# Eight-core LoRA, int8 matmul and residual: the start-up phase reordered, and the last two loads of w2 issued by ScalarE

## The chip, the cores and the metric

The kernel runs on all 8 cores of one Trainium2 chip, one launch; each core takes one of the eight batches (512 tokens) and holds all the weights' products of it. The metric is device microseconds (us) of the slowest core, lower is better. Engines are named as in the profile: PE (matmul), DVE (VectorE), ACT (ScalarE), POOL (GpSimd), SP (SyncE, which issues DMAs here).

## What is computed

For each batch, with T = 512 tokens, D = 2048:

```
low = x @ lora_A[label]                         # rank 32
y   = x @ W.T + (low @ lora_B.T) * 0.5          # first layer, close to f32
s_x = max|y| over a token / 127;  yq = round(y / s_x)        # int8 per token
s_w = max|W2| over a row  / 127;  wq = round(W2 / s_w)       # int8 per row
out = x + (yq @ wq.T) * s_x * s_w
```

## The kernel before

**First layer.** `w` comes in 16 blocks of 128 output columns (k = 0 to 15, 1 MB each, with 64 KB of lora_B rows beside it, read as `b_rows`). Each operand is split in a high and a low half, and three of the four products are taken: high by high, high by low, low by high. For the blocks 0 to 2 (`EARLY`) the halves are f32r, made while x arrives in pieces: `early_high`/`early_low` of x, `w_early` of w (two slots). From block 3 on they are f16 (`x_halves`, `w_halves`, three slots) after a scaling by powers of two: x by a factor per token (`x_factors`, from the sum of |x| over all features), w by one per block (`w_sum` on ACT, a reduce over partitions on POOL, `w_scales` on DVE).

**The sum of |x|.** ACT writes |x| to `x_abs` (`x_size`). PE sums it over partitions with a 128x128 matrix of ones, 16 matmuls of 512 columns (`sum_sizes`, L807 to L813), spread between the products of blocks 0 and 1. DVE makes the factor from it (`x_factors`, L545), then scales x in place in 8 pieces (`x_scale`), ACT writes the high halves (`x_high`), DVE the low ones (`x_low`).

**LoRA.** `lora_down` (PE, 32 matmuls, after DVE's `a_low`) gives `low_ps`; ACT copies it to `low_parts`; PE spreads it (`spread_low`); DVE copies it and subtracts (`stack_low`, L591), and multiplies it by x's factor later (`scale_low`). `lora_up(u)` ends each unit.

**Units on PE.** `units` are the blocks 0 to 12 with all tokens, then 13, 14, 15 for the first half of the tokens (units 13 to 15), and again for the second half (16 to 18). Four PSUM banks go round. A unit of block k waits for `w_low(k)` on DVE. ACT takes a finished unit (`take_y`), DVE keeps the running maximum (`y_largest`). In unit 16 PE transposes the maxima of the first half (`turn_tops(0)`, behind chunk 7), DVE makes the scales (`half_scales`), PE spreads them and DVE quantises (`quantise`).

**Second weights.** `w2` comes in 16 blocks (two slots). For each DVE takes the maxima (`w2_largest`, L620), POOL reduces them over partitions, DVE scales and writes int8 (`w2_scales`, L626), ACT widens them (`round_w2`). In the loop over k DVE does, in this order: `w_low(k)`, `b_low(k)`, `y_largest`, `w2_largest(k-5)`, `w_scales(k+1)`, `w2_scales(k-5)`.

**Output stage.** 16 units of 16 matmuls (`out_unit`, L886); DVE's `finish(n)` scales each and, for n of 8 or more, adds x. For n below 8 POOL adds x by an accumulating DMA (`add_x`). Output columns 1536 to 2047 (units 12 to 15) need blocks 12 to 15 of w2.

**What sets the order.** Each engine runs its list as written in the block of that engine; a wait holds all behind it. SP's list is one queue as well: `load_w(k)` waits until slot k mod 2 is free (`w_low(k-2)`, `b_low(k-2)` done), and the loads 14 and 15 of w2 stand between the stores of the output:

```
for n, (q, t) in enumerate(out_units):
    if n == 3:
        load_w2(14)
    elif n == 6:
        load_w2(15)
    if n < ADDED:
        sp.wait_ge(result_added[n], DMA)
```

Before the first data come, PE turns idle matmuls (`IDLE_TURNS`, L904).

Of the kernel before, what the change touches and what calls it, by code (L numbers as in the profile page):

```python
# [5 lines left out]
F32 = mybir.dt.float32  # L6
F32R = mybir.dt.float32r
F16 = mybir.dt.float16
BF16 = mybir.dt.bfloat16
# [39 lines left out]
def build_program(nc, T, D, R, L):  # L49
# [32 lines left out]
    IDLE_TURNS = 20  # L82
# [16 lines left out]
    with ExitStack() as ctx:  # L99
# [28 lines left out]
        a_raw = at("a_raw", [P, C * R], F32, at_w2_raw + 8 * K)  # L128
        low_parts = at("low_parts", [P, T], F32, at_w2_raw + 10 * K)
        spread = at("spread", [P, P], F32, at_w2_raw + 12 * K)  # L130
# [31 lines left out]
        sums_ps = abs_ps[1]  # L162
# [8 lines left out]
        w_part_loaded = [[sem(f"w_part_loaded{k}_{g}") for g in range(GROUPS)] for k in range(TOGETHER)]  # L171
        w_loaded = [sem(f"w_loaded{s}") for s in range(RAW_SLOTS)]
# [4 lines left out]
        x_abs_ready = sem("x_abs_ready")  # L177
        x_summed = sem("x_summed")
# [17 lines left out]
        low_spread = sem("low_spread")  # L196
        low_stack_ready = sem("low_stack_ready")
# [35 lines left out]

        def w_block(k):
            return w_raw[:, k % RAW_SLOTS, 0:ROW]

        def b_rows(k):
            return w_raw[:, k % RAW_SLOTS, ROW:ROW + P]
# [23 lines left out]
        def _(sp):  # L262
# [9 lines left out]
            def load_w(k):  # L272
                sp.wait_ge(w_low_ready, w_count(k - RAW_SLOTS))
                sp.wait_ge(b_ready, k - RAW_SLOTS + 1)
                sp.dma_start(w_raw[:, k % RAW_SLOTS, :], w[k]).then_inc(w_loaded[k % RAW_SLOTS], DMA)
# [100 lines left out]
        def _(act):  # L376
# [575 lines left out]
```

## Time and profile before

| | us |
|---|---|
| median of 3 runs | 283.55 (283.13 to 284.96) |
| the profiled execution | 285.44 |
| its span on the slowest core (3) | 283.2 |
| spans of the cores | 275.0 to 283.2 |
| PE busy, core 3 | 257.5 (91%) |
| DVE busy | 213.9 (76%) |
| ACT busy | 144.9 (51%) |

The span runs from the first to the last instruction of a core; the time of an execution holds a little around it. Busy time is a sum over stages with different limits, so the rows below are read by stretch and by engine. A line such as `73.01 2.35 DVE L582 ... [2.07 <-ACT w_halves L413]` says: start, length, engine and line, the tiles written and read, and in brackets how long the engine stood before it and what it then waited for. PE's rows show each matmul with its pipeline, so that starts and not lengths tell the pace.

### The profile page before, as it was taken

How to read it: one execution, taken by the hardware profiler on the slowest of the kernel's cores; microseconds unless marked ns; L12 is line 12 of the kernel's file. 1: busy time of each engine (PE TensorE's matmuls, PEld its weight loads, DVE VectorE, ACT ScalarE, POOL GpSimd, SP SyncE). 2: the span in 40 equal slices, each digit the busy share in tenths (PEclk: the TensorE clock that was granted, in tenths of full speed). 3: DMA queues.
4: the chain of work that ended last, by engine and by line, in shares of the span. 5: the costliest groups of instructions: out<-in, count | busy, mean ns of one | idle time of the engine just before them, and what ended most of it. 6: DMA issues, size and time to landing. Idle time of an engine off the chain costs nothing.

```text
span 283.2 us, 3248 instructions; the slowest of 8 cores (275.0 to 283.2 us)
## 1 busy us (share of the span) xinstructions
PE 257.5 (91%) x1277; PEld 144.7 (51%) x1277; DVE 213.9 (76%) x245; ACT 144.9 (51%) x152; POOL 36.4 (13%) x47
## 2 busy tenths in 40 slices
PE   8799999999999999999999999889999993950994
PEld 3477787854444444444444488768654441420341
DVE  1477499999699999999999999988399307318643
ACT  2899268564785786787677686228234200202000
POOL 0400000013021221201221110100006103100000
PEclk9899999999999999999999999979999997795698
DMA  7993522282647555755756644134375991970411
GB/s 127 389 326 105 216 98 61 99 305 87 239 162 283 187 219 207 265 189 176 289 185 213 216 148 148 27 124 150 71 226 57 171 245 53 100 266 0 150 74 74
DMA packets 11182, 47.65 MB, mean 168 GB/s; under 512 B 1376, under 2 KB 1376, under 8 KB 7328
## 3 DMA queue, kind: packets, MB, share of 16 engines
q1 hardware_dynamic: 9936, 45.09, 46.5%
q0 software_dynamic: 1232, 2.36, 7.1%
q8 instruction: 10, 0.16, 0.2%
q14 instruction: 4, 0.03, 0.0%
HBM read 43.25 MB, written 4.19 MB: 168 GB/s over the span
## 4 chain that ended last, share of the span: by engine, by line
DVE 47%; PE 21%; issue 15%; DMA 9%; POOL 4%; ACT 2%; SPq 1%; POOLq 0%; DVEq 0%
DVE w_halves L582 10%; DVE w_part L623 9%; PE bank L897 7%; DVE w_inverse L631 5%; DMA w_raw<-w 4%; DVE w_bytes L635 4%; DVE y_tops L618 3%; DMA result<-x 3%; DVE x_halves L563 3%; POOL w_scale L346 3%; DMA x_raw<-xt 3%; PE bank L790 3%; DVE x_raw L558 2%; PE bank L787 2%; PE bank L784 2%
## 5 line engine op out<-in xcount | busy, mean ns | idle before, releaser
L843 PE MATMUL bank<-x_halves,w_halves 128*128 128x512 f16 (+1 forms) x240 | 81.7, 340 | 0.0
L844 PE MATMUL bank<-x_halves,w_halves 128*128 128x512 f16 (+1 forms) x240 | 81.5, 340 | 0.0
L845 PE MATMUL bank<-x_halves,w_halves 128*128 128x512 f16 (+1 forms) x240 | 81.5, 339 | 0.0
L897 PE MATMUL bank<-w_ints,y_ints 128*128 128x512 bf16 x256 | 61.4, 404 | 16.0 <-DVE result L669 16.0
L430 ACT ACTIVATE w_ints<-w_bytes 128x2048 bf16<-128x2048 int8 x16 | 30.4, 1900 | 48.1 <-DVE w_bytes L635 48.1
L623 DVE TENSOR_REDUCE w_part<-w_raw 128x128 f32<-128x2048 f32 x16 | 36.4, 2278 | 23.7 <-DMA w_raw<-w 23.7
L897 PEld LDWEIGHTS bank<-w_ints,y_ints 128*128 128x128 bf16 x256 | 26.1, 103 | 50.1 <-issue 18.5
L635 DVE TENSOR_TENSOR w_bytes<-w_raw,w_inverse 128x2048 int8<-128x2048 f32 x16 | 36.7, 2292 | 0.6
L413 ACT ACTIVATE w_halves<-w_raw,w_factor 128x2048 f16<-128x2048 f32 x13 | 26.0, 2003 | 20.1 <-DVE w_factor L578 20.1
L843 PEld LDWEIGHTS bank<-x_halves,w_halves 128*128 128x128 f16 x240 | 23.7, 99 | 20.0 <-issue 2.3
L845 PEld LDWEIGHTS bank<-x_halves,w_halves 128*128 128x128 f16 x240 | 23.8, 99 | 18.4
L844 PEld LDWEIGHTS bank<-x_halves,w_halves 128*128 128x128 f16 x240 | 23.8, 99 | 17.2
L582 DVE SCALAR_TENSOR_TENSOR w_halves<-w_raw,w_factor,w_halves 128x2048 f16<-128x2048 f32 x13 | 30.5, 2346 | 2.1 <-ACT w_halves L413 2.1
L341 POOL PARTITION_ALL_REDUCE w_all<-w_top x13 | 14.4, 1110 | 101.7 <-ACT w_ints L408 59.4
L408 ACT ACTIVATE w_ints<-w_raw 128x2048 bf16<-128x2048 f32 x11 | 21.0, 1908 | 7.9 <-DMA w_raw<-w 7.7
L346 POOL PARTITION_ALL_REDUCE w_scale<-w_part x16 | 11.4, 710 | 87.3 <-DVE w_part L623 87.3
L669 DVE SCALAR_TENSOR_TENSOR result<-bank,y_scale,w_scale 128x512 f32<-128x512 f32 x16 | 11.7, 746 | 8.6 <-PE bank L897 8.6
L631 DVE RECIPROCAL w_inverse<-w_scale 128x128 f32<-128x128 f32 x16 | 15.3, 953 | 0.5
L389 ACT ACTIVATE x_halves<-x_raw 128x1024 f16<-128x1024 f32 x8 | 8.4, 1053 | 13.5 <-DVE x_raw L558 13.5
L424 ACT ACTIVATE abs_ps<-bank,w_unscale 128x512 f32<-128x512 f32 (+1 forms) x16 | 9.1, 567 | 9.5 <-PE bank L853 8.8
L513 DVE TENSOR_TENSOR early_low<-x_raw,early_high 128x1024 fp32r<-128x1024 f32 (+1 forms) x10 | 9.9, 1013 | 5.2 <-ACT early_high L382 5.2
L618 DVE TENSOR_TENSOR y_tops<-abs_ps,y_tops 128x512 f32<-128x512 f32 (+1 forms) x18 | 10.8, 602 | 3.8 <-ACT abs_ps L424 3.3
(91 smaller groups left out, 284.1 us busy)
## 6 DMA issues: line engine op xcount, KB each, us to landing
w_raw<-w SPq DMA_DIRECT2D x16, 1024.0 KB, 4.8
w_raw<-w SPq DMA_DIRECT2D x14, 1088.0 KB, 6.3
out<-result SPq DMA_DIRECT2D x16, 256.0 KB, 3.9
x_raw<-xt SPq DMA_DIRECT2D x6, 512.0 KB, 10.2
x_again<-x SPq DMA_DIRECT2D x4, 512.0 KB, 8.8
result<-x POOLq DMA_DIRECT2D x8, 256.0 KB, 7.6
w_raw<-w SPq DMA_DIRECT2D x6, 256.0 KB, 8.0
x_raw<-xt SPq DMA_DIRECT2D x4, 256.0 KB, 7.4
```

The source lines that it names most:

```text
L346: nc.gpsimd.partition_all_reduce(w2_scale[:, j * P:(j + 1) * P], w2_part[:, j % 2, :], P, bass.bass_isa.ReduceOp.max).then_inc(w2_top_read ...
L408: copy(scratch(k), w_block(k).rearrange("p (c n) -> p c n", c=C), ACT.Abs, accum_out=w_top[:, k:k + 1]).then_inc(w_top_ready, 1)
L413: copy(half(k, 0), w_block(k), ACT.Copy, scale=w_factor[:, k:k + 1]).then_inc(w_high_ready, 1)
L430: copy(w2_ints[:, q, :, m * P:(m + 1) * P].rearrange("p (c l) n -> p c l n", l=2), w2_bytes[:, :, :, :].rearrange("p c n l -> p c l n"), A ...
L582: v.scalar_tensor_tensor(out=half(k, 1), in0=w_block(k), scalar=w_factor[:, k:k + 1], in1=half(k, 0), op0=ALU.mult, op1=ALU.subtract).then ...
L623: v.tensor_reduce(w2_part[:, j % 2, :], w2_raw[:, at, :, :, :].rearrange("p c n l -> p n c l"), AX_XY, ALU.max, apply_absolute_value=True) ...
L631: step(v.reciprocal(w2_inverse[:, j % 2, :], scale))
L635: v.tensor_tensor(w2_bytes[:, :, :, :], w2_raw[:, j % RAW_SLOTS, :, :, :], w2_inverse[:, j % 2, :].unsqueeze(1).unsqueeze(3).to_broadcast( ...
L843: mm(bank, wh[:, c, :], x_halves[:, 0, c, cols], start=c == 0, stop=False)
L844: mm(bank, wh[:, c, :], x_halves[:, 1, c, cols], start=False, stop=False)
L845: mm(bank, wl[:, c, :], x_halves[:, 0, c, cols], start=False, stop=False)
L897: last = mm(bank[:, :], y_ints[:, c, t * P:(t + 1) * P], w2_ints[:, q, c, :], start=c == 0, stop=c == C - 1)
```

## The change

- **Loads.** Block 2 of `w` gets an own place (`w_third`, `b_third`) and is loaded without a wait behind the first two; `load_w(3)` and `load_w(4)` wait for blocks 0 and 1 only; w2's blocks 0 and 1 are loaded ahead of `w`'s block 5. Blocks 14 and 15 of w2 are issued by ACT behind `round_w2(12)` and `round_w2(13)`.
- **Sums.** The 16 size matmuls use a quarter of the columns of ones (32), each into 32 rows of one PSUM bank by turns; ACT copies the four partial sums (`sum_parts`) ahead of `b_high(0)`, and one more matmul (`add_sums`) adds them, within the products of block 1.
- **Low halves last.** The products of blocks 3 and 4 are cut into three passes (`by_x_high(k, 0)`, `by_x_high(k, 1)`, `by_x_low(k)`) and mixed; DVE makes most `x_low` pieces after all `x_scale`.
- **LoRA.** The copy of the spread low part goes from DVE to ACT, behind `w_sum(3)`; `turn_unscales` and `early_up` move within block 2.
- **Others.** 28 idle turns; block 5's scaling on ACT and `w_sum(6)` ahead of the first `take_y`; `turn_tops(0)` behind chunk 10; `take_y(15)` ahead of `round_w2(10)`; `y_largest(15)` and `half_scales(0)` ahead of `w2_largest(11)`.

The core of the diff (declarations and unchanged lines left out):

```diff
-    IDLE_TURNS = 20
+    IDLE_TURNS = 28
...
+        def raw_slot(k):
+            return k if k < TOGETHER else (k - EARLY) % RAW_SLOTS
...
             def load_w(k):
-                sp.wait_ge(w_low_ready, w_count(k - RAW_SLOTS))
-                sp.wait_ge(b_ready, k - RAW_SLOTS + 1)
+                last = k - EARLY if k < EARLY + RAW_SLOTS else k - RAW_SLOTS
+                sp.wait_ge(w_low_ready, w_count(last))
+                sp.wait_ge(b_ready, last + 1)
...
             def load_w2(j):
                 if j == 0:
-                    sp.wait_ge(low_spread, 1)
+                    sp.wait_ge(low_done, 1)
+                    sp.wait_ge(w_low_ready, w_count(EARLY - 1))
+                    sp.wait_ge(b_ready, EARLY)
...
-            load_w(2)
+            sp.dma_start(w_third[:, :], w[TOGETHER][:, 0:ROW]).then_inc(w_third_loaded, DMA)
+            sp.dma_start(b_third[:, :], w[TOGETHER][:, ROW:ROW + P]).then_inc(b_third_loaded, DMA)
             load_w(3)
             load_w(4)
+            load_w2(0)
+            load_w2(1)
             load_w(5)
-            load_w2(0)
             load_w(6)
-            for k in range(7, NB):
+            load_w(7)
+            for k in range(8, NB):
                 load_w2(k - LAG - 1)
                 load_w(k)
...
-                if n == 3:
-                    load_w2(14)
-                elif n == 6:
-                    load_w2(15)
...
+            act.wait_ge(x_partly_summed, 1)
+            copy(sum_parts[:, :], part_sums_ps[:, :], ACT.Copy, scale=1.0 / QUAD).then_inc(sum_parts_ready, 1)
             b_high(0)
             b_high(1)
+            early_w_high(2)
+            act.wait_ge(b_third_loaded, DMA)
+            b_high(2)
             x_high(0)
-            early_w_high(2)
-            x_high(1)
-            w_sum(3)
-            x_high(2)
-            b_high(2)
             act.wait_ge(low_done, 1)
             copy(low_parts[:, :], low_ps[:, :], ACT.Copy, scale=LORA_SCALING / 2).then_inc(low_copied, 1)
+            x_high(1)
+            x_high(2)
+            act.wait_ge(early_used, TOGETHER)
+            w_sum(3)
+            act.wait_ge(low_spread, 1)
+            copy(low_stack[:, :], spread_ps[:, :], ACT.Copy).then_inc(low_high_ready, 1)
             x_high(3)
+            x_high(4)
+            x_high(5)
             w_high(3)
             b_high(3)
-            x_high(4)
-            x_high(5)
-            w_sum(4)
             x_high(6)
             x_high(7)
+            w_sum(4)
             w_high(4)
             b_high(4)
             act.wait_ge(early_used, EARLY)
             w_sum(5)
-            take_y(0)
-            take_y(1)
-            taken = 2
-            for k in range(LAG, NB):
+            w_high(5)
+            b_high(5)
+            w_sum(6)
+            taken = 0
+            while taken < done_with[LAG - SLOTS]:
+                take_y(taken)
+                taken += 1
+            for k in range(LAG + 1, NB):
...
             round_w2(12)
+            load_w2(14)
             round_w2(13)
+            load_w2(15)
...
             def stack_low():
-                dve.wait_ge(low_spread, 1)
-                step(v.tensor_copy(low_stack[:, :], spread_ps[:, :]))
-                step.settle()
+                dve.wait_ge(low_high_ready, 1)
...
             x_scale(0)
             x_scale(1)
-            x_low(0)
             x_scale(2)
-            x_low(1)
+            early_w_low(2)
             x_scale(3)
-            early_w_low(2)
+            stack_low()
+            x_scale(4)
+            x_scale(5)
             w_scales(3)
             b_low(2)
-            x_low(2)
-            x_scale(4)
-            stack_low()
-            x_low(3)
-            x_scale(5)
+            x_scale(6)
+            x_scale(7)
             w_low(3)
             b_low(3)
-            x_scale(6)
-            x_low(4)
-            x_scale(7)
+            x_low(0)
+            take_early(0)
             w_scales(4)
-            x_low(5)
             scale_low()
-            x_low(6)
-            x_low(7)
-            x_unscales()
-            take_early(0)
+            for n in range(1, PIECES):
+                x_low(n)
+            w_scales(5)
             w_low(4)
             b_low(4)
+            x_unscales()
             take_early(1)
             take_early(2)
-            y_largest(0)
-            y_largest(1)
-            seen = 2
-            w_scales(5)
+            seen = 0
...
-                    last = mm(sums_ps[:, :], ones[:, :], x_abs[:, c, :], start=c == 0, stop=c == C - 1)
+                    last = mm(part_sums_ps[rows, :], ones[:, 0:QUAD], x_abs[:, c, :], start=c < QUADS, stop=c >= C - QUADS)
...
+            def add_sums():
+                pe.wait_ge(sum_parts_ready, 1)
+                mm(sums_ps[:, :], ones[:, :], sum_parts[:, :], start=True, stop=True).then_inc(x_summed, 1)
...
-                first_products(1, g)
+                first_products(1, g, add_sums if g == GROUPS - 1 else None)
             lora_down()
-            turn_unscales()
-            early_products(2, {4: spread_low, 12: early_up})
+            early_products(2, {1: turn_unscales, 4: spread_low, 13: early_up})
             lora_up(2)
-            arriving_products(3)
+            by_x_high(3, 0)
+            by_x_high(3, 1)
+            by_x_high(4, 0)
+            by_x_low(3)
             lora_up(3)
-            for u in range(4, UNITS):
-                products(u, {half_done[0]: {7: lambda: turn_tops(0)}, half_done[0] + 1: {2: lambda: spread_factors(0)}}.get(u))
+            by_x_low(4)
+            by_x_high(4, 1)
+            lora_up(4)
+            for u in range(5, UNITS):
+                products(u, {half_done[0]: {10: lambda: turn_tops(0)}, half_done[0] + 1: {2: lambda: spread_factors(0)}}.get(u))
```

## Rows read from the trace of the kernel before

**Rows 1.** Spans of the cores, mean granted clock: the slowest core.
```profile
core 3: 283.2 us, clock 0.948
```
**Rows 2.** Timeline of DVE, core 3: from x's factors to the last `w_low`.
```profile
34.82 0.69 DVE L548 TENSOR_SCALAR unscale<-abs_ps 128x512 int32<-128x512 int32 x1 [2.13 <-PE abs_ps L811]
...
36.47 2.36 DVE L558 TENSOR_TENSOR x_raw<-x_raw,factor 128x1024 f32<-128x1024 f32 x2
...
43.84 2.29 DVE L524 TENSOR_TENSOR w_early<-w_raw,w_early 128x2048 fp32r<-128x2048 f32 x1
...
67.42 0.35 DVE L534 SCALAR_TENSOR_TENSOR b_stack<-w_raw,w_factor,b_stack 64x128 fp32r<-64x128 f32 x1
67.80 1.29 DVE L608 TENSOR_TENSOR y<-bank,factor 128x512 f32<-128x512 f32 x2
...
73.01 2.35 DVE L582 SCALAR_TENSOR_TENSOR w_halves<-w_raw,w_factor,w_halves 128x2048 f16<-128x2048 f32 x1 [2.07 <-ACT w_halves L413]
...
82.98 2.35 DVE L582 SCALAR_TENSOR_TENSOR w_halves<-w_raw,w_factor,w_halves 128x2048 f16<-128x2048 f32 x1
...
172.45 2.35 DVE L582 SCALAR_TENSOR_TENSOR w_halves<-w_raw,w_factor,w_halves 128x2048 f16<-128x2048 f32 x1
```
**Rows 3.** Timeline of PE, core 3: the first matmul of unit 15.
```profile
174.94 0.27 PE L843 MATMUL bank<-x_halves,w_halves 128*128 128x256 f16 x1
```
**Rows 4.** Timeline of PE, core 3: output matmuls, first, longest run and last.
```profile
201.27 2.33 PE L897 MATMUL bank<-w_ints,y_ints 128*128 128x512 bf16 x10
...
206.69 26.50 PE L897 MATMUL bank<-w_ints,y_ints 128*128 128x512 bf16 x122
...
262.50 16.49 PE L897 MATMUL bank<-w_ints,y_ints 128*128 128x512 bf16 x64 [11.10 <-DVE result L669]
```
**Rows 5.** Waits of PE, core 3: total us, times, longest.
```profile
PE bank L897 <- DVE result L669: 16.0, 2, 11.1
PE low_ps L876 <- DVE y_tops L618: 2.3, 1, 2.3
```
**Rows 6.** Stretches, core 3: PE, PEld, DVE, ACT, POOL busy; PE clock; DMA share; GB/s.
```profile
9.00:20.00 11.00, 10.54 (x36) 7.79 (x36) 7.84 (x11) 10.66 (x14) 2.93 (x4) 0.84 1.02 355
...
180.00:200.00 20.00, 17.71 (x147) 14.94 (x145) 17.42 (x20) 10.12 (x12) 1.36 (x2) 0.91 0.31 106
...
235.00:260.00 25.00, 13.29 (x48) 5.28 (x48) 13.11 (x11) 1.91 (x1) 4.06 (x5) 0.74 0.53 109
```
**Rows 7.** Timeline of SP, core 3: the issue of load 14 of w2.
```profile
224.89 0.43 SPq L282 DMA_DIRECT2D w_raw<-w  x1
```
**Rows 8.** Timeline of DVE, core 3: bytes of block 12, maxima of block 14.
```profile
206.24 2.29 DVE L635 TENSOR_TENSOR w_bytes<-w_raw,w_inverse 128x2048 int8<-128x2048 f32 x1
...
235.10 2.29 DVE L623 TENSOR_REDUCE w_part<-w_raw 128x128 f32<-128x2048 f32 x1 [12.84 <-DMA w_raw<-w]
```
**Rows 9.** SP's loads of w2 (line 282), core 3: from issue to landing.
```profile
DMA to landing us min/median/max: 4.7/4.8/10.2
```
**Rows 10.** Timeline of PE, core 3: the last size sums, the first matmul of `lora_down`.
```profile
32.88 1.90 PE L811 MATMUL abs_ps<-x_abs,ones 128*128 128x512 bf16 x8
...
37.36 0.39 PE L860 MATMUL low_ps<-early_high,a_stack 128*128 128x512 f32 x1
```
**Rows 11.** Timeline of core 6: `b_high` on ACT, x's factors, first output matmuls.
```profile
32.74 0.49 ACT L404 ACTIVATE b_stack<-w_raw 128x128 fp32r<-128x128 f32 x2
...
35.67 0.68 DVE L548 TENSOR_SCALAR unscale<-abs_ps 128x512 int32<-128x512 int32 x1
...
202.21 2.33 PE L897 MATMUL bank<-w_ints,y_ints 128*128 128x512 bf16 x10
```
**Rows 12.** Timeline of ACT, core 3: `w_sum`, the copy of `low_ps`, `x_high`.
```profile
41.44 1.90 ACT L408 ACTIVATE w_halves<-w_raw 128x2048 f16<-128x2048 f32 x1
...
44.81 0.60 ACT L457 ACTIVATE low_parts<-low_ps 128x512 f32<-128x512 f32 x1 [0.24 <-PE low_ps L860]
45.31 1.05 ACT L389 ACTIVATE x_halves<-x_raw 128x1024 f16<-128x1024 f32 x1
```

More of the change, by code:

```diff
@@ L145, in build_program @@
         low_stack = little("low_stack", [P, T], F32R)
+        b_third = at("b_third", [P, P], F32, small[0])
         y_tops = little("y_tops", [P, T], F32)
@@ L232, in piece, with wait_w_loaded @@
             return slice(n * CP, (n + 1) * CP)
+        def raw_slot(k):
+            return k if k < TOGETHER else (k - EARLY) % RAW_SLOTS
         def w_block(k):
-            return w_raw[:, k % RAW_SLOTS, 0:ROW]
+            return w_third[:, :] if k == TOGETHER else w_raw[:, raw_slot(k), 0:ROW]
         def b_rows(k):
-            return w_raw[:, k % RAW_SLOTS, ROW:ROW + P]
+            return b_third[:, :] if k == TOGETHER else w_raw[:, raw_slot(k), ROW:ROW + P]
+        def wait_w_loaded(engine, k):
+            engine.wait_ge(w_loaded[raw_slot(k)], DMA * ((k - EARLY) // RAW_SLOTS + 1))
         def half(k, h):
@@ L486, in _ @@
             take_y(14)
+            take_y(15)
             round_w2(10)
-            take_y(15)
             take_y(16)
@@ L739, in _ @@
             y_largest(14)
-            w2_largest(11)
             y_largest(15)
             half_scales(0)
+            w2_largest(11)
             w2_scales(11)
@@ L787, in first_products @@
                     mm(bank, early_part(k, 1, c), early_high[:, c, :], start=False, stop=False)
+                if between:
+                    between()
                 for c in chunks:
@@ L818, in turn_unscales, with by_x_high @@
                 for t in range(NT):
-                    last = mm(abs_ps[0][:, t:t + 1], unscale[:, t * P:(t + 1) * P], ident[:, 0:1], start=True, stop=True)
+                    last = mm(part_sums_ps[:, t:t + 1], unscale[:, t * P:(t + 1) * P], ident[:, 0:1], start=True, stop=True)
                 last.then_inc(unscale_turned, 1)
-            def arriving_products(k):
-                bank = banks[k][:, :]
-                wh, wl = (w_halves[k - EARLY][:, h, :, :] for h in range(2))
-                pe.wait_ge(w_low_ready, w_count(k))
+            def by_x_high(k, h):
+                if h == 0:
+                    if k >= BANKS:
+                        wait_y_taken(pe, k - BANKS)
+                    pe.wait_ge(w_high_ready, w_count(k))
+                else:
+                    pe.wait_ge(w_low_ready, w_count(k))
                 for c in range(C):
@@ L828, in arriving_products, with by_x_low @@
                         pe.wait_ge(x_high_ready, c // CP + 1)
-                    mm(bank, wh[:, c, :], x_halves[:, 0, c, :], start=c == 0, stop=False)
-                    mm(bank, wl[:, c, :], x_halves[:, 0, c, :], start=False, stop=False)
+                    mm(banks[k % BANKS][:, :], w_halves[k - EARLY][:, h, c, :], x_halves[:, 0, c, :],
+                       start=h == 0 and c == 0, stop=False)
+            def by_x_low(k):
                 for c in range(C):
@@ L833, in arriving_products @@
                         pe.wait_ge(x_low_ready, c // CP + 1)
-                    mm(bank, wh[:, c, :], x_halves[:, 1, c, :], start=False, stop=False)
+                    mm(banks[k % BANKS][:, :], w_halves[k - EARLY][:, 0, c, :], x_halves[:, 1, c, :], start=False, stop=False)
             def products(u, between=None):
```

34 lines of the change are left out of this document (23 added, 11 removed).

## The prediction

> **What bounds the kernel now.** I read the spans of the cores first, then the timelines engine by engine, the waits of PE, and the busy time by stretch. The slowest core, core 3, spans 283.2 us [rows 1]; the profiled execution took 285.44, so 2.2 us lie around the span, and it is 1.9 us above the median of 283.55. I make the sum on core 3, then turn it into a median.
>
> The reader is to see two regimes. Up to 182 us PE hardly stops, but it is not free: DVE's chain arrives just with it. The low half of block 15, `w_low(15)`, starts at 172.45 and lasts 2.35 [rows 2], and the unit that needs it starts at 174.94 [rows 3], 0.14 later. DVE makes a block every (172.45 - 82.98) / 9 = 9.94 us, so this meeting point is fixed by when `w_low(6)` starts (82.98), and that by when `x_factors` starts on DVE, 48.2 us earlier (34.82) [rows 2]. What delays this chain delays unit 15; what shortens PE alone stops helping there.
>
> From 201.27 on PE has 256 output matmuls. 122 of them took 26.50 us, 0.217 each, so all are 55.4 us; the 22 before them took 5.42 up to 206.69, 0.6 of it small matmuls: 56.0. But PE ended at 262.50 + 16.49 = 278.99, 77.7 after the start [rows 4]. The other 21.7 is waiting, 16.0 us in two pieces behind `finish` [rows 5], and a granted clock at its lower level, 1.2 GHz, for part of the time after them (mean 0.74 in that stretch) [rows 6]. What is late is load 14 of w2: its own condition was met when `w2_scales(12)` ended at 208.5 [rows 8], but SP issued it at 224.89 [rows 7], in order behind three stores that each wait for an accumulating DMA; DVE stood 12.84 us until it landed at 235.10 [rows 8], with `finish` behind it in its queue. Load 15 repeats this.
>
> **The change, part by part.**
>
> *Loads 14 and 15 by ScalarE.* Behind `round_w2(12)` ACT issues load 14 without SP's stores ahead. By DVE's order (half_scales(1), w2_scales(12), four quantise pieces, then ACT's last `y_to_ints` and the rounding) I put that 15.5 us after the output stage begins, T, by an estimate from these pieces. The landing is bounded by 4.7 [rows 9] and 10.2 (224.89 to 235.10); so near the adds I take 10.2. From landing to bytes DVE then needs some 7 us, the same again for block 15 with one or two `finish` between, and ACT 1.9 for the rounding: T + 42. PE wants block 15 after 12 units of 16 x 0.217 and 1.1 of side work and waits, T + 42.8. So both waits go, with 0.8 us to spare. I add 0.5 for `turn_tops(1)`, whose tops come later from a DVE that is late (below). The stage becomes 56.5 instead of 77.7: **-21.2**. The two issues cost ACT about what they cost SP, 0.43 us each [rows 7], in its idle time.
>
> The Trainium skill ("DMA: Bandwidth & Descriptors", Issuing engines are not separate DMA queues) says that DMAs from any engine share the same 16 DMA engines and that another issuer saves only the issue time. By that the move would be worth about nothing. For this case the trace disagrees: what held load 14 for 16 us was an in-order queue.
>
> *Turn of the tops three chunks later, `y_largest(15)` ahead of `w2_largest(11)`, `take_y(15)` ahead of `round_w2(10)`.* PE stood 2.3 us there [rows 5], and the clock fell after it: 0.91 over 20 us, 1.8 us of work [rows 6]. The tops now come before PE asks: **-2.3**. The clock's 1.8 I do not take, since PE will now have stood just ahead of unit 15.
>
> *28 idle turns.* After 20, PE stood until 9.0 and then lost 0.16 of 11 us, 1.8 us, to the lower level [rows 6]. Eight more at 0.22 fill the gap: -1.7 on this core; on one that kept its clock nothing, or 0.5 later. Bounds 0 and -1.8.
>
> *Sums in column quarters.* The last 8 of 16 matmuls took 1.76 (32.88 to 34.64, before DVE took the sums at 34.82) [rows 10, 2], so all 3.5. Nothing in the trace runs on a quarter of the columns: the bounds are no gain and a quarter of the time, -2.6. Each quarter has rows of PSUM of its own, so I take -2.6.
>
> The Trainium skill ("TensorE: Matmul & The Clock Gate", Part 3) tells 2.38 times for three column tiles; by that the gain would be 2.0. No run here shows it yet.
>
> So the last size sum ends at S = 34.8 - 1.7 - 2.6 = 30.5. But a wait is added: ACT copies the quarters (0.5) ahead of `b_high(0)`, and on DVE `b_low`, `spread_ident` and `a_low` queue behind that, ahead of `x_factors`. From `b_high(0)` to `x_factors` takes 2.93 where PE is not the last (32.74 to 35.67 on core 6) [rows 11]. So `x_factors` starts at S + 3.5 = 34.0 instead of 34.82: **-0.8** on core 3. On core 6 the copy is only in the way: +0.5. PE, too, waits 0.6 for `a_low`.
>
> *The order on DVE up to `w_low(6)`.* The work is the same less one copy, which ACT makes in 0.60 [rows 12]; 48.2 holds 2.07 of idle time (before 73.01) [rows 2], so 45.5 of work stays. Two idle times are new.
> First, `stack_low` now stands right behind `x_scale(3)`. From the end of `a_low` DVE gets there in 1.65 (34.82 to 36.47) + 4 x 1.14 + 2.2 = 8.4 [rows 2]. What it waits for is lora_down (37.36 to 44.81, 7.45) [rows 10, 12], ACT's copy (0.5), two `x_high` (0.95 each), `w_sum(3)` (1.9) and the new copy (0.6) [rows 12]: 12.4. DVE stands 4.0.
> Second, `w_low(4)` now comes after all of `x_low`, and load 6 waits for it and for `b_low(4)`. From there DVE has `take_early` twice, `w_low(5)` and `b_low(5)`, 1.3 + 2.35 + 0.35 = 4.0 [rows 2], before `y_largest(0)`. But ACT does `w_sum(6)` ahead of `take_y(0)`. Landing is bounded by 4.7 and 10.2; no other load of this core is in flight, so I take the median 4.8 [rows 9] times 1088/1024, 5.1. With 2.0 and 0.6 on ACT that is 7.7: DVE stands 3.7.
> `w_low(6)` starts 45.5 + 4.0 + 3.7 = 53.2 after `x_factors` instead of 48.2: **+5.0** (bounds +4.6 and +10).
> The early load of block 2, the earlier loads of w2 and the low halves of x behind the high ones give PE nothing that it can keep: left alone it would be at unit 15 near 174.94 - 1.7 - 2.6 + 1 = 171.6, but `w_low(15)` ends at 34.0 + 53.2 + 89.5 + 2.35 = 179.0. It stands 7 us in all, before block 6 and unit 15.
>
> Core 3: -0.8 + 5.0 - 2.3 - 21.2 = **-19.3**, from 283.2 to 263.9. But the slowest core changes: core 6 begins its output stage at 202.21 [rows 11], with +0.5 + 5.0 - 2.3 = +3.2 at 205.4; with 56.5, and the 4.2 that follow PE's end now (278.99 to 283.2), its span is 266.1. That is -17.1 on the slowest span, 266.4 as a median. The bounds of load 6 lie mostly above, so I say **267**.
>
> **Rivals.**
> *A, the forecast:* DVE's chain about 5 later, no stall behind loads 14 and 15. Own range 264 to 270. Chance 0.58.
> *B, the front holds its gain:* `w_low(6)` starts no later than before. For it: early loads, and a PE that is ahead. Against it: DVE's queue is in order, and both idle times follow from ACT's order. 267 - 5 = 262; with `w_low(6)` 3 earlier than before, 259. Chance 0.14.
> *C, block 15 of w2 comes late:* the slack is only 0.8, and each us beyond it is one of PE, with up to 1.8 for the clock behind it. Landings of 14 instead of 10.2 give 267 + 3 + 1.8 = 272. For it: 10.2 beside a median of 4.8 [rows 9]. Chance 0.22.
> *D, the same or slower:* the DMA engines, not SP's queue, are what is slow: loads 14 and 15 crawl beside x_again, adds and stores. It decides when block 15 is ready 16 us after PE wants it, at landings near 26 us: 283 and more. No row is near that. Chance 0.06. The skill's rule above would end here.
> *The quarters don't run side by side:* up to 2.6 later on core 3, 0 to 2 on the slowest: 269, inside A.
>
> **How the numbers follow.** 267 is A's. Of B the upper half lies above 261, of C the lower two thirds below 273; the range 261 to 273 leaves out about 0.2. 1% is about what a measurement of this kernel can tell from no change. A, B and C are all faster by more (below 280.7): 0.94. D splits into 0.03 and 0.03.
>
> **What would show it.** Right: ACT issues two loads, and PE's output matmuls run without a gap over 1 us; DVE idle some 4 us before `stack_low` and again before the first `y_largest`; `w_low(6)` starts 53 us after `x_factors`; PE waits for `w_halves` before block 6 and unit 15; the size sums take 0.9. Wrong: `w_low(15)` no later than before; waits of PE on `w_ints` or `finish` late in the output stage; sums that still take 3.5.

## The result: 269.84 us, and the profile after

The changed kernel takes 269.84 us (median, 269.15 to 270.88) beside 283.34 of the kernel before on the same chip: ratio 0.9522, 95% interval 0.9465 to 0.9579. 267.0 was forecast, with 261 to 273 as range. Some executions of any kernel run at a lower granted clock, all of e9 to e11 among them (a mean of 0.90 to 0.97 per core; the kernel before took 299.74 us beside them); their times are left out here, and of e9 to e11 only gaps within an execution are read.

The profiled execution took 270.88, the slowest span 268.8, so 2.1 lie around it. The spans of the cores after, core 3 for the prediction's sum and the slowest, core 6:

```profile
core 3: 266.2 us, clock 0.990
...
core 6: 268.8 us, clock 0.987
```

The timeline of DVE on core 3, from x's factors to the last `w_low`; it answers to [rows 2]:

```profile
36.31 0.68 DVE L582 TENSOR_SCALAR unscale<-abs_ps 128x512 int32<-128x512 int32 x1
...
48.94 1.39 DVE L629 TENSOR_TENSOR low_stack<-spread_ps,low_stack 32x512 fp32r<-32x512 f32 x2 [4.15 <-ACT low_stack L484]
...
80.83 0.69 DVE L648 COPY y_tops<-abs_ps 128x512 f32<-128x512 f32 x1 [3.58 <-ACT abs_ps L438]
...
89.62 2.35 DVE L616 SCALAR_TENSOR_TENSOR w_halves<-w_raw,w_factor,w_halves 128x2048 f16<-128x2048 f32 x1
...
179.10 2.35 DVE L616 SCALAR_TENSOR_TENSOR w_halves<-w_raw,w_factor,w_halves 128x2048 f16<-128x2048 f32 x1
```

The reader is to see both idle times where they were forecast, 4.15 and 3.58, and `w_low(6)` 53.3 behind `x_factors` instead of 48.2. But `x_factors` itself starts at 36.31, later than before (34.82) and not earlier.

The timeline of PE on core 3: a middle and the last group of size sums with the matmuls behind the last, unit 15 (its first, and one 1.6 us on), and the output matmuls [rows 3, 4, 10]:

```profile
25.44 0.40 PE L841 MATMUL abs_ps<-x_abs,ones 128*32 128x512 bf16 x4
...
26.80 1.07 PE L813 MATMUL bank<-early_high,w_early 128*128 128x512 f32 x4
...
32.17 0.62 PE L841 MATMUL abs_ps<-x_abs,ones 128*32 128x512 bf16 x8
...
33.75 1.08 PE L813 MATMUL bank<-early_high,w_early 128*128 128x512 f32 x4
...
181.59 0.27 PE L883 MATMUL bank<-x_halves,w_halves 128*128 128x256 f16 x1 [4.34 <-DVE w_halves L616]
...
183.19 0.42 PE L883 MATMUL bank<-x_halves,w_halves 128*128 128x256 f16 x1
...
205.41 2.33 PE L937 MATMUL bank<-w_ints,y_ints 128*128 128x512 bf16 x10
...
211.51 50.67 PE L937 MATMUL bank<-w_ints,y_ints 128*128 128x512 bf16 x234
```

The last 234 of the 256 output matmuls now run without a gap, and PE ends at 211.51 + 50.67 = 262.18, 56.77 after the stage began; before it was 77.72. Unit 15 begins at 181.59, after PE stood 4.34 us for `w_low(15)`; soon after, its matmuls take 0.42 instead of 0.27.

The waits of PE on core 3 (total, times, longest), beside [rows 5]:

```profile
PE bank L883 <- DVE w_halves L616: 7.2, 2, 4.3
...
PE low_ps L900 <- DVE a_stack L621: 0.5, 1, 0.5
PE low_ps L916 <- DVE y_tops L651: 0.5, 1, 0.5
```

The 16.0 us behind `finish` are gone; the 2.3 for the tops before unit 18 are gone (the 0.5 that is left stands in the output stage, for `turn_tops(1)`); 7.2 for `w_low` are new.

The stretches of [rows 6] on core 3 (PE, PEld, DVE, ACT, POOL busy; PE clock; DMA share; GB/s):

```profile
9.00:20.00 11.00, 10.20 (x43) 6.97 (x42) 7.28 (x10) 10.13 (x14) 2.33 (x6) 1.00 1.03 334
...
180.00:200.00 20.00, 18.41 (x153) 15.94 (x153) 15.56 (x19) 6.16 (x10) 1.41 (x2) 0.91 0.31 107
235.00:260.00 25.00, 25.00 (x117) 11.36 (x116) 16.35 (x20) 3.82 (x2) 1.56 (x2) 1.00 0.56 167
```

The timeline of ACT on core 3: the last size passes, block 6's sum, the first issue and the rounding of block 12 that stands ahead of it in ACT's list, the second issue, and the last rounding of w2:

```profile
30.05 1.99 ACT L402 ACTIVATE x_abs<-x_raw 128x1024 bf16<-128x1024 f32 x2
...
78.31 1.91 ACT L425 ACTIVATE w_ints<-w_raw 128x2048 bf16<-128x2048 f32 x1 [5.52 <-DMA w_raw<-w]
...
217.91 0.38 ACTq L452 DMA_DIRECT2D w_raw<-w  x1
218.87 1.89 ACT L447 ACTIVATE w_ints<-w_bytes 128x2048 bf16<-128x2048 int8 x1
...
226.46 0.35 ACTq L452 DMA_DIRECT2D w_raw<-w  x1
...
243.03 1.91 ACT L447 ACTIVATE w_ints<-w_bytes 128x2048 bf16<-128x2048 int8 x1 [5.75 <-DVE w_bytes L668]
```

And on core 3 the landing of ACT's two loads, then that of the ten pieces of x, then the early load of block 2 among the DMA issues (KB, us to landing):

```profile
DMA to landing us min/median/max: 5.3/7.6/9.9
```
```profile
DMA to landing us min/median/max: 7.1/9.2/17.9
```
```profile
w_third<-w SPq DMA_DIRECT2D x1, 1024.0 KB, 20.2
```

### The profile page after: what moved, and what is told of

Its sections match the earlier page's. It is cut to its first block, busy times and chain, and to the rows that moved or that the text cites. A ratio compares the mean times of both kernels' runs of the same rounds, so it can differ in the third digit from the quotient of the medians.

```text
span 268.8 us, 3274 instructions; the slowest of 8 cores (264.4 to 268.8 us)
## 1 busy us (share of the span) xinstructions
PE 254.4 (95%) x1286; PEld 142.3 (53%) x1286; DVE 213.2 (79%) x244; ACT 145.7 (54%) x154; POOL 36.0 (13%) x47
## 4 chain that ended last, share of the span: by engine, by line
DVE 37%; PE 27%; DMA 12%; issue 11%; ACT 5%; SPq 4%; POOL 3%; DVEq 0%; ACTq 0%
PE bank L937 20%; DVE w_halves L616 10%; DVE w_part L656 9%; DMA x_raw<-xt 7%; DMA w_raw<-w 6%; DVE w_inverse L664 4%; DVE y_tops L651 3%; POOL w_scale L363 3%; PE low_ps L900 3%; DVE w_bytes L668 3%; SPq L285 2%; DVE x_raw L592 2%; SPq L280 2%; DVE b_stack L568 1%; PE bank L883 1%
## 5 line engine op out<-in xcount | busy, mean ns | idle before, releaser
L883 PE MATMUL bank<-x_halves,w_halves 128*128 128x512 f16 (+1 forms) x224 | 76.3, 340 | 7.0 <-DVE w_halves L616 7.0
L885 PE MATMUL bank<-x_halves,w_halves 128*128 128x512 f16 (+1 forms) x224 | 76.3, 341 | 0.0
L884 PE MATMUL bank<-x_halves,w_halves 128*128 128x512 f16 (+1 forms) x224 | 76.1, 340 | 0.0
L937 PE MATMUL bank<-w_ints,y_ints 128*128 128x512 bf16 x256 | 55.8, 379 | 0.0
L937 PEld LDWEIGHTS bank<-w_ints,y_ints 128*128 128x128 bf16 x256 | 24.9, 98 | 29.6
L883 PEld LDWEIGHTS bank<-x_halves,w_halves 128*128 128x128 f16 x224 | 22.3, 99 | 25.6 <-issue 10.4
L885 PEld LDWEIGHTS bank<-x_halves,w_halves 128*128 128x128 f16 x224 | 22.2, 99 | 16.9 <-issue 0.7
L884 PEld LDWEIGHTS bank<-x_halves,w_halves 128*128 128x128 f16 x224 | 22.4, 100 | 16.0 <-issue 0.8
L616 DVE SCALAR_TENSOR_TENSOR w_halves<-w_raw,w_factor,w_halves 128x2048 f16<-128x2048 f32 x13 | 30.5, 2345 | 0.0
L867 PE MATMUL bank<-x_halves,w_halves 128*128 128x512 f16 x64 | 14.2, 379 | 0.0
L552 DVE TENSOR_TENSOR w_early<-w_raw,w_early 128x512 fp32r<-128x512 f32 x8 | 5.5, 691 | 9.8 <-ACT w_early L410 9.8
```

The costliest lines, as they stand in the source:

```text
L616: v.scalar_tensor_tensor(out=half(k, 1), in0=w_block(k), scalar=w_factor[:, k:k + 1], in1=half(k, 0), op0=ALU.mult, op1=ALU.subtract).then ...
L883: mm(bank, wh[:, c, :], x_halves[:, 0, c, cols], start=c == 0, stop=False)
L884: mm(bank, wh[:, c, :], x_halves[:, 1, c, cols], start=False, stop=False)
L885: mm(bank, wl[:, c, :], x_halves[:, 0, c, cols], start=False, stop=False)
L937: last = mm(bank[:, :], y_ints[:, c, t * P:(t + 1) * P], w2_ints[:, q, c, :], start=c == 0, stop=c == C - 1)
```

## The experiments

**Theories.** *1:* the tail's gain is the order of SP's queue, and nothing else is needed for it. *2:* the front loses, through the two idle times that the new order gives DVE; PE's standing ahead of unit 15 then brings the lower clock on top. *3:* the front's start (`x_factors`) is late because the load of block 2 right behind x delays x's last pieces, and because the column quarters save less than counted. Rivals: the gain comes from all parts together; the order on DVE doesn't matter since PE is the bound; the sums on PE, or ACT's copy ahead of `b_high(0)`, and not x, hold `x_factors`.

To keep the scatter of single cores out, this table has means over the eight cores, each from the profiled execution's timelines: the end of ACT's last size pass, the start of `x_factors`, from there to `w_low(6)`, from `w_low(15)` to the start of the output stage T, T itself, and the stage (T to PE's end). The ratio is to the kernel before on the same chip; e1 to e4, e5 to e8 and e12 ran on three different chips, so between these groups small differences of the medians say little.

| kernel | median us, ratio [95%] | size pass | `x_factors` | to `w_low(6)` | `w_low(15)` to T | T | stage |
|---|---|---|---|---|---|---|---|
| before | 283.34 | 30.21 | 34.59 | 48.4 | 28.5 | 200.9 | 73.7 |
| changed | 269.84, 0.9522 [0.9465, 0.9579] | 32.10 | 36.37 | 53.7 | 26.2 | 205.8 | 56.7 |
| e1 | 265.95, 0.9376 [0.9310, 0.9442] | 31.48 | 35.71 | 48.8 | 27.8 | 201.8 | 56.0 |
| e2 | 288.89, 1.0188 [1.0125, 1.0250] | 32.82 | 37.47 | 53.9 | 25.7 | 206.6 | 73.2 |
| e3 | 270.03, 0.9508 [0.9461, 0.9556] | 31.14 | 36.25 | 53.6 | 25.9 | 205.2 | 56.7 |
| e4 | 269.85, 0.9522 [0.9453, 0.9591] | 32.57 | 36.87 | 51.2 | 27.2 | 204.7 | 56.7 |
| e5 | 263.21, 0.9331 [0.9284, 0.9378] | 31.22 | 35.59 | 48.3 | 24.7 | 198.1 | 56.7 |
| e6 | 262.80, 0.9287 [0.9141, 0.9433] | 31.60 | 37.19 | 45.9 | 24.8 | 197.4 | 56.7 |
| e7 | 262.35, 0.9316 [0.9201, 0.9431] | 32.70 | 37.19 | 46.5 | 24.7 | 197.9 | 56.7 |
| e8 | 272.46, 0.9659 [0.9611, 0.9708] | 32.33 | 38.50 | 53.4 | 26.1 | 207.5 | 56.7 |
| e12 | 261.34, 0.9183 [0.9123, 0.9244] | 32.57 | 36.36 | 46.6 | 24.7 | 197.2 | 56.1 |

### e1: the kernel before, with ACT's two loads alone

```diff
-                if n == 3:
-                    load_w2(14)
-                elif n == 6:
-                    load_w2(15)
...
             round_w2(12)
+            load_w2(14)
             round_w2(13)
+            load_w2(15)
```

> The kernel before, with one edit: loads 14 and 15 of w2 are issued by ScalarE behind round_w2(12) and round_w2(13) instead of by SP between the stores. Theory 1 (SP's in-order queue held the loads; the rebuilt front phase costs time): the output stage shrinks from 77.7 to about 56 us on core 3, PE's two waits behind finish go, the front stays as before (output stage begins at 199 to 203); about 264 us, ratio 0.93, that is some 5 us faster than the whole change. Rival (the DMA engines are full there, and the front phase is what gained): PE still waits over 10 us in the output stage, 278 us or more.

Measured 265.95, ratio 0.9376: faster than the whole change, whose interval lies above. The stage falls from 73.7 to 56.0 on the mean. PE on core 3, the longest run of output matmuls, and in its waits the tops, still there:

```profile
208.68 50.67 PE L899 MATMUL bank<-w_ints,y_ints 128*128 128x512 bf16 x234
```
```profile
PE low_ps L878 <- DVE y_tops L620: 2.3, 1, 2.3
```

What follows: these two loads are more than the whole gain; all other parts together cost 3.9 us (269.84 - 265.95).

### e2: the changed kernel, with the two loads back on SP

```diff
+                if n == 3:
+                    load_w2(14)
+                elif n == 6:
+                    load_w2(15)
...
-            load_w2(14)
...
-            load_w2(15)
```

> The changed kernel with one edit undone: loads 14 and 15 of w2 stand again in SP's queue between the stores. Theory 1: the output stage is again 76 us or more, and begins 4 to 6 us later than in the kernel before; about 288 us, ratio 1.015, slower than the kernel before. Rival (the front carries the gain): it stays within 4 us of 270.

Measured 288.89, slower than before by 1.9% (interval 1.3 to 2.5). The waits of PE and SP's issue of the two loads (among stores), core 3:

```profile
PE bank L939 <- DVE result L704: 15.9, 2, 11.1
```
```profile
229.75 0.44 SPq L300 DMA_DIRECT2D w_raw<-w  x1
231.73 17.47 SPq L337 DMA_DIRECT2D out<-result  x3
249.24 0.43 SPq L300 DMA_DIRECT2D w_raw<-w  x1
```

The 15.9 us behind `finish` are back, as in [rows 5], with the new front in place. So Theory 1 holds from both sides: the same bytes, in another engine's list. Another place in SP's own list, ahead of the stores, was not run.

### e5: e1 with the tops' turn and order of the change

```diff
             take_y(14)
-            round_w2(10)
             take_y(15)
+            round_w2(10)
...
-            w2_largest(11)
             y_largest(15)
             half_scales(0)
+            w2_largest(11)
...
-                products(u, {half_done[0]: {7: lambda: turn_tops(0)}, ...
+                products(u, {half_done[0]: {10: lambda: turn_tops(0)}, ...
```

> The kernel before with loads 14 and 15 issued by ScalarE (as the run before_act_loads, 266.4 us) and the second small part of the change: turn_tops(0) behind chunk 10, take_y(15) ahead of round_w2(10), y_largest(15) and half_scales(0) ahead of w2_largest(11). Theory 4 (these edits take away PE's 2.3 us behind y_tops and the lower clock after it, and both are on the path where PE has not just stood before unit 15): from w_low(15) to the output stage 24.7 to 25.4 us instead of 27.2 to 29.0, 263 us, 3 below the run without them. Rival (PE's wait only moves to the next tops or scales): 266.

Measured 263.21. `w_low(15)` to T falls by 3.1 on the mean: the wait of 2.3, and the lower clock that followed it. The waits of PE on core 3 are small:

```profile
PE bank L845 <- DVE w_halves L584: 0.5, 1, 0.5
PE low_ps L878 <- DVE y_tops L620: 0.5, 1, 0.5
```

So with the tail and the tops of the change and the front of before, the kernel is 6.6 us faster than with the new front. PE stands no longer than 0.5 us here, and 24.7 us from `w_low(15)` to T is what it needs at the full clock.

### e4 and e7: filling DVE's idle times

e4 moves `stack_low` behind all of `x_scale`, which covers the first idle time. e7 does that and brings `w_low(4)` forward, so that `load_w(6)` is issued sooner:

```diff
             x_scale(3)
-            stack_low()
             x_scale(4)
             x_scale(5)
-            w_scales(3)
-            b_low(2)
             x_scale(6)
             x_scale(7)
+            stack_low()
+            w_scales(3)
+            b_low(2)
+            x_low(0)            # from here on e7 alone
+            x_low(1)
             w_low(3)
             b_low(3)
-            x_low(0)
+            x_low(2)
...
-            for n in range(1, PIECES):
-                x_low(n)
-            w_scales(5)
+            x_low(3)
             w_low(4)
             b_low(4)
+            x_low(4)
+            x_low(5)
             x_unscales()
+            w_scales(5)
+            x_low(6)
+            x_low(7)
```

> The changed kernel; on DVE the pieces 4 to 7 of x_scale stand ahead of stack_low instead of behind it, so that DVE has work while ACT copies the spread low part. Theory 3 (DVE's idle 4.15 us before stack_low delays w_low(6), and that delays unit 15): the idle time goes, but w_high(3) on ACT (behind x_high 3 to 5) then holds w_low(3) for about 2 us; w_low(6) starts 2 us earlier after x_factors (53.3 becomes 51.3), PE's waits for w_halves shrink from 7 to about 5, 268 us. Simple reading (the idle time is the whole loss): 4 us earlier, 266. Rival (this idle time costs nothing, PE or ACT is the bound): 270.

> As the run both_idles_third, but with the load of block 2 of w where the change has it, right behind x. Theory 2 after the run third_after_x (x's last pieces come about 1 us later with that load behind them, but then the sums on PE are the next to be late): 0 to 1 us above both_idles_third, 263. Theory 2 as first put: 2 us above.

e4: 269.85, a miss on the time. `w_low(6)` comes 2.5 us sooner after `x_factors`, as expected. On core 3 half of the idle time moved on to the wait for ACT's scaling of block 3; and the stretch behind PE's stand ahead of unit 15 ran at a lower clock, 0.83 instead of 0.91:

```profile
54.65 2.35 DVE L616 SCALAR_TENSOR_TENSOR w_halves<-w_raw,w_factor,w_halves 128x2048 f16<-128x2048 f32 x1 [2.02 <-ACT w_halves L430]
```
```profile
180.00:200.00 20.00, 18.55 (x145) 15.64 (x146) 14.46 (x19) 6.03 (x10) 1.41 (x2) 0.83 0.31 107
```

With `w_low(15)` to T 1.0 longer and x 0.5 later in this execution, T came only 1.0 sooner, and the time did not fall. PE's waits for `w_halves` fell from 6.4 to 5.1 on the mean, but not the stand ahead of unit 15: in the changed kernel it is 4.3 us on three cores and 1.6 to 2.7 on five, in e4 4.3 on all eight. The three cores need 26.3 to 27.1 from `w_low(15)` to T, e4's cores 26.3 to 27.6; so about half of the 1.0 goes with the longer stands. Why core 3 needs 27.4 in e4 and 26.3 in the changed kernel, behind stands of 4.3 both times, is left open.

e7: 262.35. Both idle times are gone from DVE's timeline (core 3; the rows have no bracket), and PE hardly waits:

```profile
50.48 1.40 DVE L629 TENSOR_TENSOR low_stack<-spread_ps,low_stack 32x512 fp32r<-32x512 f32 x2
...
75.58 0.69 DVE L648 COPY y_tops<-abs_ps 128x512 f32<-128x512 f32 x1
```
```profile
PE bank L888 <- DVE w_halves L616: 1.0, 1, 1.0
```

`w_low(6)` follows `x_factors` by 46.5 instead of 53.7 (-7.2) and the clock's loss goes (-1.5), against 0.8 from a later x: T is 7.9 sooner. Theory 2 holds, and the rival that the order on DVE doesn't matter falls.

### e3 and e6: the load of block 2 waits for x's last piece

e3 is the changed kernel, e6 is e7, each with:

```diff
+            sp.wait_ge(x_loaded[len(arrivals) - 1], DMA)
             sp.dma_start(w_third[:, :], w[TOGETHER][:, 0:ROW]).then_inc(w_third_loaded, DMA)
```

> The changed kernel; SP issues the load of block 2 of w (1.1 MB) only when the last piece of x has landed, instead of right behind it in the queue. Theory 2 (that load shares the DMA engines with the last pieces of x and makes them late): the last size pass on ACT ends 1 to 4 us earlier on cores 1, 3, 4, 6, 7, x_factors starts by as much earlier, 36.3 becomes about 34.3 on core 3; 268 us, 1.5 to 2.5 below the change. Rival (x comes late by chance of the run, or because of the other cores): x_factors where it was, 270.

> The changed kernel with DVE's order mended: x_scale 4 to 7 ahead of stack_low, x_low 0 and 1 ahead of w_low(3), w_low(4) and b_low(4) ahead of most of x_low (so that load 6 is issued earlier); and the load of block 2 of w issued when x has landed. Theory 3 in full: both idle times of DVE go, w_low(6) starts 46 to 48 us after x_factors instead of 53.3 to 53.7; PE's waits for w_halves go from 7 to 0 to 2, and with them the lower clock before the output stage, which begins at about 199 instead of 206; 262.5 us. Rival (PE would be the bound just behind, as it waits for x_low instead): over 267.

e3: 270.03, a miss: the size pass ends 1.0 sooner, but `x_factors` only 0.1, 5.1 behind the pass instead of 4.3. In the changed kernel PE begins the last eight sums 0.11 to 0.14 behind the size pass on every core: x is what comes last. In e3 it begins them 1.0 behind the pass on the mean, at 32.14 instead of 32.23, since PE is now late with the products ahead of them. ACT's copy of the sums on core 3 of e3 waits for PE, as it does not in the changed kernel:

```profile
33.79 0.60 ACT L471 ACTIVATE sum_parts<-abs_ps 128x512 bf16<-128x512 f32 x1 [1.08 <-PE abs_ps L842]
```

e6: 262.80, not distinct from e7. So the load does delay x, and taking that away buys nothing: of Theory 3 the load's part is a delay, but not a price. The mean end of the size pass over the eleven kernels of the table shows the delay: 32.1 to 32.8 in the six with the load right behind x (changed, e2, e4, e7, e8, e12), 30.2 to 31.6 in the five with it later (before, e1, e3, e5, e6); the means differ by 32.5 - 31.1 = 1.4, and by 1.1 if only e3 and e6, with the new front, stand for the five. The longest landing of a piece of x goes with it (17.3 against 15.7 us, means over cores and kernels); the median landing of the large pieces does not (12.1 against 12.0). Between executions of one front the pass scatters about as much (before and e1: 1.3), so a single pair would show little.

### e8: the size sums with all 128 columns

```diff
-                    last = mm(part_sums_ps[rows, :], ones[:, 0:QUAD], x_abs[:, c, :], start=c < QUADS, stop=c >= C - QUADS)
+                    last = mm(part_sums_ps[:, :], ones[:, :], x_abs[:, c, :], start=c == 0, stop=c == C - 1)
```

(and the copy's scale 1/128 for 1/32.)

> The changed kernel with the size sums on all 128 columns again (the copy and the one added matmul stay). By the trace of the change the quarters cost PE 0.6 for four matmuls and 0.8 for the last eight, against 0.9 and 1.75: the whole gain is 1.6 us, not the 2.6 of the prediction. So x_factors starts 1.0 (where x's arrival is last) to 1.6 us later; 271 us. If the quarters gave the 2.6: 272.5. If nothing: 270.

Measured 272.46, 2.6 above the changed kernel: a miss beside the 271 expected, and the number given there for a gain of 2.6. But T is only 1.7 later on the mean, and the two kernels ran in different groups, so the time does not size the gain. `x_factors` is 2.1 later, 0.2 of it with the size pass: it comes 6.2 behind the pass instead of 4.3, 1.9 more. The timeline of PE on core 3, a group of four, the last eight, and what follows each:

```profile
19.23 1.04 PE L841 MATMUL abs_ps<-x_abs,ones 128*128 128x512 bf16 x4
...
21.04 1.09 PE L813 MATMUL bank<-early_high,w_early 128*128 128x512 f32 x4
...
32.00 1.90 PE L841 MATMUL abs_ps<-x_abs,ones 128*128 128x512 bf16 x8
...
34.66 1.08 PE L813 MATMUL bank<-early_high,w_early 128*128 128x512 f32 x4
```

From a group's start to the second group of products behind it, less the 0.91 of the four products between: full width 1.81 - 0.91 = 0.90 for four and 2.66 - 0.91 = 1.75 for eight. In the changed kernel the eight took 33.75 - 32.17 - 0.91 = 0.67, and the four at 25.44 took 26.80 - 25.44 - 0.91 = 0.45. Over the three groups: 3.55 against 1.57, a gain of 2.0 on PE, close to the 1.9 of e8 in `x_factors`.

### e9: `b_high` ahead of the copy; e11: 20 idle turns

```diff
-            act.wait_ge(x_partly_summed, 1)
-            copy(sum_parts[:, :], part_sums_ps[:, :], ACT.Copy, scale=1.0 / QUAD).then_inc(sum_parts_ready, 1)
             b_high(0)
             b_high(1)
+            act.wait_ge(x_partly_summed, 1)
+            copy(sum_parts[:, :], part_sums_ps[:, :], ACT.Copy, scale=1.0 / QUAD).then_inc(sum_parts_ready, 1)
```

> The changed kernel, with ACT making b_high(0) and b_high(1) before it waits for PE's sums and copies them, so that b_low, a_low and x_factors on DVE are no longer queued behind that copy. Theory (the added wait and copy cost the front): from the end of ACT's last size pass to x_factors about 3.0 us instead of 4.3, PE's wait of 0.5 for a_stack gone, the output stage 1.0 to 1.3 earlier, 268.6 us. Rival (x_factors is bound by PE's last sums, as when the third load was put back): no change, 270.

```diff
-    IDLE_TURNS = 28
+    IDLE_TURNS = 20
```

> The changed kernel with 20 idle matmuls ahead of the first data, as before the change. Theory (the turns are worth something only where PE's sums end last): lower granted clock between 9 and 20 us on some cores, as in the kernel before, 1 to 1.8 us of PE's work there, x_factors later by 0 to 1 us since x's last size pass bounds it as well: 270.5. Rival of the prediction (all 1.7 us reach the end): 271.5.

Of e9 the gap on ACT and DVE is read: `x_factors` follows the size pass by 3.79 on cores 4 to 7, instead of 4.27; the a_stack wait is gone from PE's list. ACT on core 6 of e9:

```profile
29.20 1.99 ACT L402 ACTIVATE x_abs<-x_raw 128x1024 bf16<-128x1024 f32 x2
31.09 1.04 ACT L467 ACTIVATE a_stack<-a_raw 128x1024 fp32r<-128x1024 f32 x1
32.04 0.49 ACT L421 ACTIVATE b_stack<-w_raw 128x128 fp32r<-128x128 f32 x2
32.72 0.60 ACT L472 ACTIVATE sum_parts<-abs_ps 128x512 bf16<-128x512 f32 x1 [0.18 <-PE abs_ps L841]
```

So the copy's place costs 0.5, not the 1.3 that I expected of e9: `a_low`, behind ACT's `b_high`, is what is left ahead of `x_factors`. In e11 the clock between 9 and 20 us is 0.82 to 0.84 on four cores and 0.96 to 0.99 on the others, where e9 and e10, with 28 turns, have 0.93 to 1.00 on all. `x_factors` comes 5.6 to 8.1 behind the size pass on those four and 4.4 to 4.9 on the others. That is a sign that with 20 turns PE's sums are last again where the clock falls; what the turns are worth in time is not shown.

### e12: e7 with `b_high` first and `turn_tops(1)` later

Beside the edit of e9:

```diff
-                out_unit(n, {0: {9: lambda: turn_tops(1)}, 1: {5: lambda: spread_factors(1)}}.get(n))
+                out_unit(n, {0: {12: lambda: turn_tops(1)}, 1: {8: lambda: spread_factors(1)}}.get(n))
```

> The version with DVE's two idle times filled (262.4 us), with b_high(0) and b_high(1) ahead of the copy, turn_tops(1) behind chunk 12 instead of 9 and spread_factors(1) behind chunk 8 instead of 5, measured a second time. Theory: the wait of 0.5 for y_tops in the output stage goes and x_factors follows the last size pass 0.5 sooner (3.8 us instead of 4.3); with that 261.4. Rival (PE is the bound between x_factors and unit 15 by now): only the wait for y_tops goes, 261.9.

(e10 was the same kernel.) Measured 261.34, ratio 0.9183 [0.9123, 0.9244]: the fastest of all. The gap from the size pass to `x_factors` is 3.79 or 3.80 on every core, the stage 56.1 instead of e7's 56.7. PE on core 3, its wait for `w_low`, and the stretch around unit 15, where it stood after the change:

```profile
PE bank L888 <- DVE w_halves L616: 0.9, 1, 0.9
```
```profile
180.00:200.00 20.00, 20.00 (x175) 17.03 (x173) 17.83 (x20) 10.67 (x14) 0.70 (x1) 1.00 0.31 106
```

## Why the prediction was right, and where it was not

**The likeliest case came, 2.8 us above its number.** On core 6, T was forecast at 205.4 and the span at 266.1; they are 208.03 and 268.8. That core 6 would be the slowest was in part luck: it is in two of the four executions, core 0 and core 7 are in the others.

**The tail, right.** Stage on core 3 56.77, forecast 56.5. It had more room than I counted: ACT issued load 14 at T + 12.5, not T + 15.5. The 15.5 was right for the end of `round_w2(12)` (218.87 + 1.89 = T + 15.4), but the issue, behind that rounding in ACT's list, left 0.96 before the rounding began. The last rounding ended at 243.03 + 1.91 = 244.9, T + 39.5 and not T + 42. So the slack ahead of unit 12 (T + 42.8) was 3.3, not 0.8, and rival C had less for it than I gave. The landings (9.9 and 5.3) lie within the bounds 4.7 and 10.2. Rival D falls by e1 and e2: what was saved is not issue time (0.4 a load) but the place in an in-order list behind stores that wait. By the rule of the Trainium skill ("DMA: Bandwidth & Descriptors", Issuing engines are not separate DMA queues) only issue time could be saved; here the measurement decides otherwise.

**The 0.5 for `turn_tops(1)`: right size, wrong reason.** The wait of 0.5 is there, but e5 has it with a front that isn't late. Three chunks later it is gone (e12).

**The tops, right.** `w_low(15)` to T on core 3 is 26.31, forecast 26.5 (28.82 - 2.3). That the clock's part does not come on the mean while PE stands ahead of unit 15 is shown by e5 and e7: without that stand 24.7.

**The DVE order, right.** 53.3 from `x_factors` to `w_low(6)`, forecast 53.2; idle times 4.15 and 3.58, forecast 4.0 and 3.7; PE stood 7.2, forecast 7. Core 6 had 54.8: its load of block 6 came late enough for 4.62 of idle time before `y_largest(0)`, the side to which I had said that its bound lay.

**The failed step: `x_factors` at 34.0 on core 3.** It started at 36.31, 2.3 later, and on core 6 at 37.45 instead of 36.2. What follows the last sum was right: 36.31 - (32.17 + 0.67) = 3.47, forecast 3.5. Wrong was S, the end of the last sum, forecast at 30.5 and found at 32.8, in two terms.
- *Quarters, -2.6:* 2.0 by the rows, 1.9 by e8. This is 0.6 of the 2.3. Each of the three groups costs some 0.22 more than a quarter of its full width (0.45 for 0.90 / 4, 0.67 for 1.75 / 4). The figure of the Trainium skill ("TensorE: Matmul & The Clock Gate", Part 3; 2.38 times for three column tiles, hence 2.0) was the nearer. The trace has 3.55 / 1.57 = 2.3 times for four.
- *x's arrival, not in the sum:* S = 34.8 - 1.7 - 2.6 lets PE alone set the last sum. On core 3 of the kernel before that held, as x came early there: the size pass ended at 26.82 + 1.99 = 28.81, 4.1 ahead of the last sums (32.88). In the changed kernel it ended at 32.04, and the sums began 0.13 behind it. The rows, first of before, then of the changed kernel (core 3; PE at the same place in both, and a later stand for a piece of x):

```profile
26.82 1.99 ACT L385 ACTIVATE x_abs<-x_raw 128x1024 bf16<-128x1024 f32 x2
```
```profile
15.61 1.07 PE L787 MATMUL bank<-early_high,w_early 128*128 128x512 f32 x4
```
```profile
14.37 1.07 PE L813 MATMUL bank<-early_high,w_early 128*128 128x512 f32 x4
...
29.67 0.73 PE L810 MATMUL bank<-early_high,w_early 128*128 128x512 f32 x2 [0.42 <-ACT early_high L399]
```

 The clock for which the idle turns stand did come, 1.00 from 9 to 20 us instead of 0.84, and at 14.37 PE was 1.24 ahead of before. But from there to the last sums it took 17.80 instead of 17.27, though two groups of sums took 0.9 less, and so was only 0.71 ahead. On core 6 the size pass ended at 33.18 instead of 31.88, and these 1.3 are its whole miss in `x_factors`.
- *Within that, the early load of block 2, "nothing":* I asked what it gives PE, not what it takes from x, whose pieces were still on their way. It came right behind them and took 20.2 us to land, and the longest landing of a piece of x went from 14.6 to 17.9 on core 3 (before's row below); over eleven kernels the delay of the size pass is 1.4 on the mean. Still e3 shows that without it PE is late instead and `x_factors` gains 0.1. Core 3's pass ended at 31.55 in e1, with the front of before, so much of its 3.2 is scatter; how much of it is the load stays open.

```profile
DMA to landing us min/median/max: 7.1/8.2/14.6
```

The added copy's 0.5 was right (e9, e12). In sum the front starts 1.3 to 2.3 late, and core 6 gets 1.5 more up to `w_low(6)`; these are the 2.7 by which its span misses.

**What the forecast did not draw out.** It had the front as a loss (+5.0 - 0.8 on core 3), and e1, e5 and e7 confirm this: it costs 6.6 us as it stands (e5), and filling DVE's idle times gives that back. e7 is 7.5 us faster than the changed kernel. Against e5 it is 0.9 by the medians, within both intervals, and T is only 0.2 sooner; so that the early loads and cheaper sums are worth anything beside the front of before is not shown. With the two small moves of e12 it is 1.9, and the intervals part, but 0.6 of that lies in the output stage.

## What to carry to other kernels

A load that stands behind stores in an engine's in-order list is as late as what the stores wait for; look for the row that issues it and the row that met its condition, and give it to a queue where nothing ahead waits. When an order is rebuilt, walk each in-order engine through the new list and ask at every entry when its input comes: idle time on an engine that feeds the bound one can be paid in full (7.2 us here), and paid again when TensorE's clock falls behind the stand; filling only half of it gained nothing (e4). Before you count a saving on one engine, look for what comes last right behind it: here x's arrival took the place of PE's sums, and in e3 PE took that of x. A load sent early can delay something more urgent that is still landing (1.4 us here), even where that costs nothing yet.

## What was not expected of the hardware

- Four 128x512 sums on 32 columns each, in places of their own, cost PE 0.45 us beside 0.90 at full width, and eight 0.67 beside 1.75: the first four of a group pay twice what the next four do.
- Behind a stand of 4.34 us PE's granted clock went to its lower level within unit 15 (matmuls of 0.42 instead of 0.27); 0.91 over 180 to 200 us on core 3, 0.83 in e4 behind a stand as long. On the mean a late operand so costs 1.5 us more than its wait (26.2 against 24.7). Not on every core: in the changed kernel core 1 stood 1.57 and needed 24.65, the other seven stood 2.65 to 4.34 and needed 26.0 to 27.1; but in e2, e3 and e8 five cores that stood 2.8 to 3.1 needed 24.64 or 24.65.
- ACT's DMA issue, behind a rounding in its list, left 0.96 us before that rounding began (217.91 and 218.87 on core 3; 0.95 on core 0).
- x's arrival scatters between executions of one front by about as much as the early load moved it (30.2 and 31.5 on the mean for before and e1), so single executions can't price such a move.
